# Reordering attention steps 6 and 7, router ranking and the first pair's chain in a one-core tower kernel

## The chip, the cores and the metric

The kernel runs on one core of one Trainium2 chip. The metric is the device time of one execution in microseconds; the median of several runs counts. The core's engines each work through a queue of their own in order: TensorE (PE, with PEld for its weight loads), VectorE (DVE), ScalarE (ACT), GpSimd (POOL) and SyncE (SP), which issues the transfers. They wait for each other by semaphores, written out by hand in this kernel. "Line L1478" is a line of the kernel before.

## What is computed

64 sequences of 125 frames of 256 features become 8 tokens each (blocks of 16 frames), so 512 tokens of 256. Then, all in float32:

```
h = layernorm(concat(conv, std, max) @ proj) + pos                      # tokens
h = h + attn(layernorm(h))        # S1 = k1'v1/n, S2 = k2'v2/n, 16 heads; y = q S1 mean(v2) g1 + sum(S1*S2) g2
                                  #     + q S2 mean(v1) g3 + q (S1*S2) g4; layernorm; @ Wo + bo
x = layernorm(h); s = x @ w_router                                       # one score for each token
h = h + where(rank(s) < 6 of 8, gelu(x @ w_block), x)                    # top 6 tokens of each sequence
u = layernorm(h)
x1 = u + spiral_conv(layernorm(u)); h = h + x1 + silu(layernorm(x1) @ w1 + b1) @ w2 + b2
out = h + (h @ CB.T) * SCB / 127 + bias
```

## The kernel before

The 512 tokens are four tiles of 128 tokens (16 sequences of 8), and the tiles go in two pairs, 0 and 1. A first part, up to about 103 us, reads `x`, transposes it on TensorE, runs the convolution and the pooling; the change does not touch it. The second part is attention, the router block, the spiral convolution, the MLP and the last linear layer.

Attention goes in eight steps n = 0 to 7: a tile and one half of its heads each, so steps 4 to 7 belong to pair 1. A step is a chain over three engines. TensorE forms the per-sequence products S (`s_step`, L1463, 64 records in psA); ScalarE masks and copies them to `smix` (`smix_step`, L670, two activations at L678); VectorE multiplies S1 and S2 (`s12_step`, L997); TensorE applies the queries (`query_step`, L1483, 64 records); VectorE picks each token's own sequence out (`pick_sequence`, L1005) and adds the parts into `y` (`own_sequence`, L1013 and L1015). `s_step(n)` waits for `pick_sequence(n-1)`, because they share the banks of psA; `query_step(n)` waits for both `smix` and `s12` of n.

Between the steps of pair 1 stand the later stages of pair 0: output projection (`wo_linear`, `wo_residual` L1022), the transposes of `h` for the router (`T_FFN`), `raw_scores` (L1508), `ffn_linear` (L1517), `score_linear` (L1521), which puts the eight scores of a sequence before each token, the ranking (`router_select`, L1050), `gelu` on ScalarE, `ffn_residual` (L1076) with the statistics for the next layernorm (`stats`, L906), `u_norm` (L1086), the transposes of that for the spiral convolution (`T_SPIRAL`), `spiral_filter` in two halves of 16 records (L1526), `spiral_back`, `spiral_residual` (L1110), `normalise(LN_MLP, 0)`, the transposes for the MLP (`T_MLP`, L1632), and the MLP itself: eight `w1_chunk`, of which chunk c+4 waits for the `silu` of chunk c, and `w2` behind the last.

GpSimd has, in this stretch, `expand_plain(3)`, then `diagonals` (L415), 16 small instructions that build the spiral's matrices, `residual_bo(1)` (L477, one 128x512 addition), and for each pair the additions L505, L508 and L511.

The order of every queue is the order of the calls at the end of each engine's block: ScalarE's L732 to L756, VectorE's L1184 to L1213, TensorE's L1599 to L1637. ScalarE holds one table of functions at a time; `preload` (L524) computes one element with a function to bring its table in early, so that a table load (ACT_TABLE_LOAD at L528) stands there. `stay_warm(bank, n)` (L1245) issues n transposes of the identity whose result nobody reads.

## Time and profile before

| | us |
|---|---|
| median of 3 runs | 247.67 |
| lowest, highest | 247.24, 250.33 |
| the profiled execution | 248.6 |
| its span, first to last instruction | 246.9 |
| TensorE busy | 216.1 |
| VectorE busy | 155.5 |
| ScalarE busy | 108.7 |
| GpSimd busy | 56.5 |

The span is what the trace covers; the execution's time is 1.7 us more. A busy TensorE is not TensorE at its best: its records are pipelined and their length changes with the granted clock, which the profile gives as a share of 2.4 GHz (0.50 is 1.2 GHz). The mean over the span is 0.951.

### The profile page before, as it was taken

How to read it: one execution, taken by the hardware profiler on the slowest of the kernel's cores; microseconds unless marked ns; L12 is line 12 of the kernel's file. 1: busy time of each engine (PE TensorE's matmuls, PEld its weight loads, DVE VectorE, ACT ScalarE, POOL GpSimd, SP SyncE). 2: the span in 40 equal slices, each digit the busy share in tenths (PEclk: the TensorE clock that was granted, in tenths of full speed). 3: DMA queues.
4: the chain of work that ended last, by engine and by line, in shares of the span. 5: the costliest groups of instructions: out<-in, count | busy, mean ns of one | idle time of the engine just before them, and what ended most of it. 6: DMA issues, size and time to landing. Idle time of an engine off the chain costs nothing.

```text
span 246.9 us, 4832 instructions
## 1 busy us (share of the span) xinstructions
PE 216.1 (88%) x2014; PEld 175.1 (71%) x2014; DVE 155.5 (63%) x292; ACT 108.7 (44%) x193; POOL 56.5 (23%) x102
## 2 busy tenths in 40 slices
PE   6869999999996999789798999952974989998994
PEld 6869998888885888676365456732663878897872
DVE  1405984999999999998565675678236170233214
ACT  0533676374266456313565129851312096117511
POOL 5000080000030000003895248960032000422011
PEclk9979999999999999999999999996599569999999
DMA  6999999999700000450000000000000000000101
GB/s 249 284 253 346 235 224 315 243 240 197 213 1 0 3 0 0 145 194 3 0 4 3 3 3 3 4 3 0 3 3 0 0 1 3 0 0 0 46 0 42
DMA packets 8559, 20.15 MB, mean 82 GB/s; under 512 B 1224, under 2 KB 6489, under 8 KB 7002
## 3 DMA queue, kind: packets, MB, share of 16 engines
q1 hardware_dynamic: 8503, 19.82, 29.9%
q8 instruction: 16, 0.26, 0.5%
q14 instruction: 6, 0.05, 0.1%
q10 hardware_dynamic: 34, 0.02, 0.0%
HBM read 19.31 MB, written 0.52 MB: 80 GB/s over the span
## 4 chain that ended last, share of the span: by engine, by line
PE 56%; DVE 22%; ACT 10%; DMA 5%; issue 5%; SPq 0%; ACTq 0%; DVEq 0%
PE psA L1305 9%; DMA region_x<-in_x 5%; PE psA L1414 5%; PE psA L1354 4%; PE psA L1552 4%; PE psA L1493 4%; DVE region_raw L816 3%; PE psA L1478 3%; PE psB L1552 3%; PE psA L1661 3%; PE psB L1293 3%; DVE trees L830 2%; PE psB L1534 2%; DVE trees L816 2%; ACT region_raw L562 2%
## 5 line engine op out<-in xcount | busy, mean ns | idle before, releaser
L1305 PE MATMUL psA<-region_wT,region_xT 128*128 128x256 f32 x256 | 60.7, 380 | 0.0
L1305 PEld LDWEIGHTS psA<-region_wT,region_xT 128*128 128x128 f32 x256 | 46.5, 191 | 5.1
L830 DVE TENSOR_TENSOR trees<-region_xT 128x1024 f32<-128x1024 f32 x16 | 19.0, 1219 | 12.7 <-ACT region_xT L549 12.7
L549 ACT ACTIVATE region_xT<-psB 128x512 f32<-128x512 f32 (+3 forms) x36 | 18.0, 545 | 19.3 <-PE psB L1293 19.3
L486 POOL TENSOR_TENSOR region_xT<-region_xT,mask_seq 128x512 f32<-128x512 f32 x8 | 8.8, 1129 | 50.0 <-DVE region_xT L983 50.0
L562 ACT ACTIVATE region_raw<-region_raw 128x2048 f32<-128x2048 f32 x8 | 15.3, 1917 | 9.6 <-DVE region_raw L864 9.6
L864 DVE SCALAR_TENSOR_TENSOR region_raw<-blocksum,region_xT 128x2048 f32<-128x2048 f32 x8 | 18.5, 2354 | 0.2
L816 DVE TENSOR_TENSOR region_raw<-region_raw 128x2048 f32<-128x2048 f32 (+2 forms) x12 | 16.8, 1400 | 0.3
L1293 PE MATMUL psB<-ident,region_x 128*128 128x128 f32 x96 | 14.7, 295 | 2.6 <-DMA region_x<-in_x 2.6
L678 ACT ACTIVATE trees<-psA,mask_head 128x512 f32<-128x512 f32 x16 | 10.1, 684 | 13.8 <-PE psA L1478 13.8
L1293 PEld LDWEIGHTS psB<-ident,region_x 128*128 128x128 f32 x96 | 12.8, 153 | 4.3 <-DMA region_x<-in_x 2.8
L816 DVE TENSOR_TENSOR trees<-trees 128x1024 f32<-128x1024 f32 (+1 forms) x16 | 15.3, 958 | 0.5
L997 DVE SCALAR_TENSOR_TENSOR trees<-trees,psA 128x512 f32<-128x512 f32 x8 | 5.5, 686 | 15.8 <-ACT trees L678 15.8
L528 ACT ACT_TABLE_LOAD x9 | 11.5, 1283 | 5.9 <-issue 5.8
L1493 PE MATMUL psA<-trees,region_wT 32*32 32x128 f32 x512 | 9.1, 295 | 5.4 <-DVE trees L997 5.4
L1493 PEld LDWEIGHTS psA<-trees,region_wT 32*32 32x32 f32 x512 | 6.4, 107 | 9.6 <-issue 8.9
L1362 PE MATMUL psB<-ident,region_x 128*128 128x128 f32 x44 | 7.8, 308 | 5.1 <-DVE region_x L1093 2.5
L1354 PE MATMUL psA<-proj_space,comb 128*128 128x256 f32 x48 | 10.8, 381 | 1.2 <-ACT comb L613 1.2
L1362 PEld LDWEIGHTS psB<-ident,region_x 128*128 128x128 f32 x44 | 5.6, 156 | 7.4 <-issue 3.3
L1552 PE MATMUL psA<-region_wT,region_raw 128*128 128x256 f32 x32 | 9.5, 450 | 1.5 <-ACT region_wT L639 1.5
L1354 PEld LDWEIGHTS psA<-proj_space,comb 128*128 128x128 f32 x48 | 9.0, 190 | 2.5 <-issue 1.4
L505 POOL TENSOR_TENSOR region_wT<-region_x,last_tok 128x512 f32<-128x512 f32 x2 | 2.5, 1272 | 35.2 <-DVE region_x L922 35.2
(214 smaller groups left out, 409.7 us busy)
## 6 DMA issues: line engine op xcount, KB each, us to landing
region_x<-in_x SPq DMA_DIRECT2D x5, 1024.0 KB, 16.0
region_raw<-in_L_tok_conv_w SPq DMA_DIRECT2D x4, 1024.0 KB, 13.1
diag_space<-in_x SPq DMA_DIRECT2D x2, 1024.0 KB, 19.6
region_raw<-in_L_attn_w SPq DMA_DIRECT2D x2, 1024.0 KB, 6.3
region_x<-in_x SPq DMA_DIRECT2D x1, 960.0 KB
proj_space<-in_L_tok_proj_w SPq DMA_DIRECT2D x1, 768.0 KB, 15.0
region_raw<-in_L_attn_Wk SPq DMA_DIRECT2D x2, 256.0 KB, 8.4
region_raw<-in_L_attn_Wv SPq DMA_DIRECT2D x2, 256.0 KB, 8.7
```

The lines of the kernel that those rows point to most:

```text
L549: last = nc.scalar.activation(dst[:, g0:g1, :, 0:n1], src[:, g0:g1, :, 0:n1], ACT.Copy)
L562: nc.scalar.activation(piece, piece, ACT.Square).then_inc(squared, 1)
L816: return V.tensor_tensor(out=buf[:, 0:n, :] if out is None else out, in0=buf[:, 0:n, :] if out is None else buf[:, 0, :], in1=buf[:, n:2 * ...
L830: made = tree(V.tensor_tensor(out=buf[:, 4 * half:4 * half + 4, :], in0=xT[:, i % 2, k:k + 4, :], in1=xT[:, i % 2, k + 4:k + 8, :], op=op))
L864: V.scalar_tensor_tensor(out=centred[:, ks, :], in0=blocksum[:, :].unsqueeze(1).to_broadcast([P, KB // 2, D]), scalar=-1.0 / KB, in1=xT[:, ...
L1293: last = T(psB[:, q % 4, (2 * k + dh) * P:(2 * k + dh + 1) * P], x_half(n // (QUADS // 2))[:, 2 * (q % (QUADS // 2)) + k, dh * P:(dh + 1) ...
L1305: last = M(psA[:, i % 2, 0:D], xT[:, i % 2, 2 * q + k, dh * P:(dh + 1) * P], wT[:, 2 * q + k, dh, :], start=(q == 0 and k == 0 and dh == 0 ...
L1354: last = M(psA[:, (3, 1)[pr], (t % 2) * D:(t % 2 + 1) * D], comb[:, c, t * P:(t + 1) * P], projT[:, c, :], start=(c == 0), stop=(c == 3 * ...
L1362: last = T(T_bank(s, pr)[:, (2 * hh + t) * P:(2 * hh + t + 1) * P], src[:, 2 * pr + t, hh * P:(hh + 1) * P], ident[:, :])
L1414: last = M((psA[:, 2 + t // 2, :] if out is None else out)[:, (t % 2) * D:(t % 2 + 1) * D], lhs[:, c, t * P:(t + 1) * P], rhs[:, c, :], st ...
L1493: last = M(psA[32 * r:32 * r + 32, g, 3 * P:4 * P], q[gg, hh, t * P + 32 * r:t * P + 32 * r + 32], s[gg, n % 2, r, :], start=(m == 0), sto ...
L1552: last = M(w1_bank(n)[:, 0:2 * P], w1[:, k, c * P:(c + 1) * P], uT[:, k, 2 * P * pr:2 * P * (pr + 1)], start=(k == 0), stop=(k == DH - 1))
```

## The change

On TensorE, `score_linear(pr)` gets a second matmul, identity times the two columns of scores, so that each token's own score lands beside the eight of its sequence; `score_linear(0)` goes ahead of `query_step(5)`. `s_step(6)`, `query_step(6)`, `s_step(7)` and `query_step(7)` stand closer together: 14 `stay_warm` transposes are put between the first two, 8 behind `s_step(7)`, then the transposes for the spiral convolution, and `query_step(7)` stands before the first half of `spiral_filter(0)` instead of behind it. The transposes for the MLP of pair 0 (L1632) keep their place in TensorE's queue, behind `ffn_linear(1)`.

On VectorE, the ranking is cut in two functions. `router_counts` copies scores and own scores, and takes for each tile one fused instruction for ties (equal, times `slot_lt`) and one for higher scores (greater, plus ties); `router_select` reduces them and makes the selections, with `keep[2]` straight from the rank. `router_counts(0)` stands ahead of `pick_sequence(5)`, `router_select(0)` behind it and ahead of `own_sequence(5)`. `ffn_residual` loses its statistics to `l1_stats`, which for pair 0 stands behind `pick_sequence(6)`. `l1_norm(0)` goes behind step 7, `spiral_residual(0)` ahead of `ffn_stats(1)`.

On ScalarE, the copy of `last_tok` comes over from VectorE, behind `gelu(0)`, and the table load for the root goes ahead of `smix_step(6)`. `smix_step(7)` goes ahead of the spiral's `evac_T`. The copy of pair 1's `T_FFN` transposes goes ahead of `ln_sqrt(LN_MLP, 0)`.

The diff, without the declarations of buffers and semaphores:

```diff
@@ -738,17 +738,19 @@
             smix_step(5)
             preload(ACT.Gelu_apprx_tanh)
             gelu(0)
+            act.wait_ge(cols_T, 2)
+            nc.scalar.activation(last_tok[:, :], psB[:, 1, 0:D], ACT.Copy).then_inc(last_tok_made, 1)
+            preload(ACT.Sqrt)
             smix_step(6)
-            preload(ACT.Sqrt)
             u_sqrt(0)
             ln_sqrt(LN_L1, 0)
+            smix_step(7)
             evac_T(T_SPIRAL, 0, 'L1_attn_ln_gamma', 'L1_attn_ln_beta')
-            smix_step(7)
             evac_T(T_WO, 1)
             ln_sqrt(LN_Y, 1)
             filtered(0)
+            evac_T(T_FFN, 1)
             ln_sqrt(LN_MLP, 0)
-            evac_T(T_FFN, 1)
             ln_sqrt(LN_FFN, 1)
             evac_T(T_MLP, 0, 'L1_attn_ln_gamma', 'L1_attn_ln_beta')
             preload(ACT.Gelu_apprx_tanh)
@@ -1047,24 +1049,31 @@
                 dve.wait_ge(score_made, pr + 1)
                 V.tensor_tensor(out=sc_rhs[:, part, :], in0=slot2(score[:, part]), in1=tok2(slot[:, :]), op=ALU.mult).then_inc(score_rhs, 1)
 
+            def router_counts(pr):
+
+                dve.wait_ge(score_all, pr + 1)
+                V.tensor_copy(sc_all[:, pr, :], psB[:, 2 + pr, 0:2 * NB + 2]).then_inc(sc_copied, 1)
+                dve.wait_ge(sc_copied, pr + 1)
+                tied, higher = (sc_t[:, n] for n in range(2))
+                for n, t in enumerate((2 * pr, 2 * pr + 1)):
+                    allsc, own = sc_all[:, pr, n * NB:(n + 1) * NB], sc_all[:, pr, 2 * NB + n:2 * NB + n + 1]
+                    V.scalar_tensor_tensor(out=tied[:, t, :], in0=allsc, scalar=own, in1=slot_lt[:, :],
+                                           op0=ALU.is_equal, op1=ALU.mult).then_inc(sc_tied, 1)
+                for n, t in enumerate((2 * pr, 2 * pr + 1)):
+                    allsc, own = sc_all[:, pr, n * NB:(n + 1) * NB], sc_all[:, pr, 2 * NB + n:2 * NB + n + 1]
+                    dve.wait_ge(sc_tied, t + 1)
+                    V.scalar_tensor_tensor(out=higher[:, t, :], in0=allsc, scalar=own, in1=tied[:, t, :],
+                                           op0=ALU.is_gt, op1=ALU.add).then_inc(sc_higher, 1)
+
             def router_select(pr):
+
                 part = slice(2 * pr, 2 * pr + 2)
-                dve.wait_ge(score_all, pr + 1)
-                allsc = sc_all[:, part, :]
-                V.tensor_copy(allsc, psB[:, 2 + pr, 0:2 * NB].rearrange("p (t j) -> p t j", t=2)).then_inc(sc_copied, 1)
-                dve.wait_ge(sc_copied, pr + 1)
-                own, higher, tied = (sc_t[:, n, part] for n in range(3))
-                step(V.tensor_tensor(out=own, in0=allsc, in1=tok2(slot[:, :]), op=ALU.mult))
-                step(V.tensor_reduce(out=sc_self[:, part], in_=own, axis=AX.X, op=ALU.add))
-                V.tensor_tensor(out=higher, in0=allsc, in1=slot2(sc_self[:, part]), op=ALU.is_gt)
-                step(V.tensor_tensor(out=tied, in0=allsc, in1=slot2(sc_self[:, part]), op=ALU.is_equal))
-                step(V.tensor_tensor(out=tied, in0=tied, in1=tok2(slot_lt[:, :]), op=ALU.mult))
-                step(V.tensor_tensor(out=higher, in0=higher, in1=tied, op=ALU.add))
-                step(V.tensor_reduce(out=rank[:, part], in_=higher, axis=AX.X, op=ALU.add))
-                V.tensor_scalar(sel[:, 0, part], rank[:, part], TOPK - 0.5, None, ALU.is_lt)
-                V.tensor_scalar(sel[:, 1, part], rank[:, part], TOPK - 0.5, None, ALU.is_gt).then_inc(sel_made, 1)
-                dve.wait_ge(sel_made, pr + 1)
-                V.tensor_tensor(out=keep[:, 2, part], in0=rs[:, part], in1=sel[:, 1, part], op=ALU.mult).then_inc(keep_step, 1)
+                dve.wait_ge(sc_higher, 2 * pr + 2)
+                V.tensor_reduce(out=rank[:, part], in_=sc_t[:, 1, part, :], axis=AX.X, op=ALU.add).then_inc(ranked, 1)
+                dve.wait_ge(ranked, pr + 1)
+                V.scalar_tensor_tensor(out=keep[:, 2, part], in0=rank[:, part], scalar=TOPK - 0.5, in1=rs[:, part],
+                                       op0=ALU.is_gt, op1=ALU.mult).then_inc(keep_step, 1)
+                V.tensor_scalar(sel[:, part], rank[:, part], TOPK - 0.5, None, ALU.is_lt).then_inc(sel_made, 1)
                 dve.wait_ge(keep_step, 3 * pr + 1)
                 V.tensor_scalar(keep[:, 0, part], keep[:, 2, part], 1.0, None, ALU.add).then_inc(keep_step, 1)
                 V.scalar_tensor_tensor(out=keep[:, 1, part], in0=mv[:, part, 0], scalar=-1.0, in1=keep[:, 2, part],
@@ -1076,10 +1085,14 @@
             def ffn_residual(pr):
 
                 dve.wait_ge(gelu_done, pr + 1)
+                dve.wait_ge(sel_made, pr + 1)
                 for t in (2 * pr, 2 * pr + 1):
                     dve.wait_ge(kept, t + 1)
-                    V.scalar_tensor_tensor(out=h[:, t, :], in0=g_act[:, t, :], scalar=sel[:, 0, t:t + 1], in1=h[:, t, :],
+                    V.scalar_tensor_tensor(out=h[:, t, :], in0=g_act[:, t, :], scalar=sel[:, t:t + 1], in1=h[:, t, :],
                                            op0=ALU.mult, op1=ALU.add).then_inc(h2_made, 1)
+
+            def l1_stats(pr):
+
                 dve.wait_ge(h2_made, 2 * pr + 2)
                 stats(LN_L1, pr, h)
 
@@ -1188,28 +1201,30 @@
             own_sequence(4)
             s12_step(5)
             router_scores(0)
+            router_counts(0)
             pick_sequence(5)
+            router_select(0)
             own_sequence(5)
-            router_select(0)
-            dve.wait_ge(cols_T, 2)
-            V.tensor_copy(last_tok[:, :], psB[:, 1, 0:D]).then_inc(last_tok_made, 1)
             s12_step(6)
             ffn_residual(0)
             pick_sequence(6)
+            l1_stats(0)
             own_sequence(6)
             u_norm(0)
             s12_step(7)
-            l1_norm(0)
             pick_sequence(7)
             own_sequence(7)
+            l1_norm(0)
             y_stats(1)
             wo_residual(1)
+            spiral_residual(0)
             ffn_stats(1)
-            spiral_residual(0)
             normalise(LN_MLP, 0, y, u)
             router_scores(1)
+            router_counts(1)
             router_select(1)
             ffn_residual(1)
+            l1_stats(1)
             u_norm(1)
             l1_norm(1)
             spiral_residual(1)
@@ -1521,7 +1536,8 @@
             def score_linear(pr):
                 pe.wait_ge(score_rhs, pr + 1)
                 M(psB[:, 2 + pr, 0:2 * NB], same_seq[:, :], sc_rhs[:, 2 * pr:2 * pr + 2, :].rearrange("p t j -> p (t j)"),
-                  start=True, stop=True).then_inc(score_all, 1)
+                  start=True, stop=True)
+                M(psB[:, 2 + pr, 2 * NB:2 * NB + 2], ident[:, :], score[:, 2 * pr:2 * pr + 2], start=True, stop=True).then_inc(score_all, 1)
 
             def spiral_filter(pr, parts=range(DH)):
 
@@ -1606,21 +1622,23 @@
             raw_scores(0)
             pe.wait_ge(kv_biased, 2 * TILES)
             ffn_linear(0)
+            score_linear(0)
             query_step(5)
-            score_linear(0)
             pe.wait_ge(last_rep, 1)
             for dh in range(DH):
                 last = T(psB[:, 1, dh * P:(dh + 1) * P], lastT[:, dh, :, :], ident[:, :])
             last.then_inc(cols_T, 1)
             s_step(6)
+            pe.wait_ge(vscaled, TILES)
+            stay_warm(psB[:, 3, :], 14)
             query_step(6)
-            pe.wait_ge(vscaled, TILES)
+            s_step(7)
+            stay_warm(psB[:, 3, :], 8)
             after_ln_T(T_SPIRAL, 0, y, un_made, 1)
-            s_step(7)
+            query_step(7)
             pe.wait_ge(diag_made, DH)
             pe.wait_ge(last_tok_made, 1)
             spiral_filter(0, (0,))
-            query_step(7)
             after_ln_T(T_WO, 1, y, y_made, STEPS)
             spiral_filter(0, (1,))
             wo_linear(1)
```

## Rows read from the trace of the kernel before

**Rows 1.** The page, part 2: TensorE's granted clock in 40 slices of 6.17 us.

```profile
PEclk9979999999999999999999999996599569999999
```

**Rows 2.** Windows: stretch, its length, busy us (records) by engine, granted clock, DMA.

```profile
164.20:168.40 4.20, 0.00 (x0) 0.00 (x0) 3.85 (x19) 2.75 (x4) 0.12 (x1) 0.96 0.00 0
168.50:178.00 9.50, 6.99 (x138) 4.59 (x139) 4.42 (x14) 2.77 (x6) 0.00 (x0) 0.50 0.01 2
187.20:192.60 5.40, 1.92 (x14) 1.67 (x13) 4.19 (x15) 0.96 (x3) 1.26 (x1) 0.94 0.00 0
192.70:202.00 9.30, 8.34 (x24) 6.71 (x24) 4.45 (x21) 4.72 (x9) 0.00 (x0) 0.50 0.00 1
```

**Rows 3.** Chain that ended last, in order of time: start, us, engine, line.

```profile
150.33 0.44 PE psB L1362 x4
...
157.95 1.05 PE psB L1514 x8
159.00 1.83 PE psB L1414 x8
...
161.87 0.70 DVE trees L1005
...
168.46 1.53 PE psA L1493 x64
...
173.57 2.31 PE psA L1478 x64
...
179.51 1.01 PE psA L1493 x56
...
182.74 2.23 PE psB L1534 x16
184.97 1.82 PE psA L1414 x8
...
191.35 1.36 PE psB L1514 x8
192.71 3.62 PE psA L1414 x8
...
198.39 3.75 PE psA L1552 x8
...
203.95 1.73 PE psA L1552 x8
```

**Rows 4.** TensorE's timeline: start, us, line, records, idle before and releaser.

```profile
161.76 0.40 PE L1523 MATMUL psB<-sc_rhs,same_seq 128*128 128x16 f32 x2
162.01 0.42 PE L1613 MATMUL psB<-ident,region_raw 128*128 128x128 f32 x2
162.71 1.48 PE L1478 MATMUL psA<-region_wT,region_xT 32*32 32x256 f32 x64 [0.28 <-DVE trees L1005]
```

**Rows 5.** VectorE: lines L1048 and L1015 (min/median/max ns), then its timeline.

```profile
L1048 DVE TENSOR_TENSOR sc_rhs<-score,slot x2: 176/250/325, 160.2 to 193.0; 128x16 f32<-128x16 f32 x2
...
L1015 DVE TENSOR_TENSOR region_x<-trees x8: 291/293/1314, 128.2 to 181.7; 128x128 f32<-128x128 f32 x8
...
163.15 1.31 DVE L1015 TENSOR_TENSOR region_x<-trees 128x128 f32<-128x128 f32 x1
...
167.64 0.68 DVE L997 SCALAR_TENSOR_TENSOR trees<-trees,psA 128x512 f32<-128x512 f32 x1
```

**Rows 6.** GpSimd's timeline: `residual_bo(1)`, behind the diagonals.

```profile
163.04 1.27 POOL L477 TENSOR_TENSOR region_x<-region_x,rows 128x512 f32<-128x512 f32 x1
```

**Rows 7.** ScalarE's timeline around step 6, the late root, and the MLP.

```profile
164.29 1.27 ACT L678 ACTIVATE trees<-psA,mask_head 128x512 f32<-128x512 f32 x2 [2.58 <-PE psA L1478]
...
190.52 0.30 ACT L629 ACTIVATE sd<-mv,eps 128x2 f32<-128x2 f32 x1 [4.91 <-DVE mv L912]
...
197.22 1.02 ACT L639 ACTIVATE region_wT<-psB,col 128x256 f32<-128x256 f32 x2 [5.74 <-PE psB L1362]
...
201.91 0.82 ACT L706 ACTIVATE region_xT<-psA,col 128x256 f32<-128x256 f32 x2
```

More of the change, by code:

```diff
@@ L164, in build_tower @@
         sc_rhs = sb("sc_rhs", [P, TILES, NB])
-        sc_t = sb("sc_t", [P, 3, TILES, NB])
-        sc_all = sb("sc_all", [P, TILES, NB])
-        sc_self = sb("sc_self", [P, TILES])
+        sc_t = sb("sc_t", [P, 2, TILES, NB])
+        sc_all = sb("sc_all", [P, PAIRS, 2 * NB + 2])
         rank = sb("rank", [P, TILES])
-        sel = sb("sel", [P, 2, TILES])
+        sel = sb("sel", [P, TILES])
         R = {n: rows[:, j, :] for j, n in enumerate(ROWS)}
@@ L227, in build_tower @@
         sc_copied = sem("sc_copied")
+        sc_tied, sc_higher, ranked = sem("sc_tied"), sem("sc_higher"), sem("ranked")
         hbo_made, wo_done, h1_made = sem("hbo_made"), sem("wo_done"), sem("h1_made")
```

## Prediction

> **What bounds the kernel now.** I read the page first: its row of TensorE's granted clock shows full speed nearly everywhere except in slices 28, 29, 32 and 33 of 40 [rows 1]. The thing to look for is what stands in front of those. The view of windows tells how much that is: from 164.2 to 168.4 us TensorE does nothing, and afterwards, until 178, the granted clock is 0.50, that is 1.2 GHz of 2.4; from 187.2 to 192.6 it works 1.92 of 5.40 us, and until 202 it is at 0.50 again [rows 2]. Each low stretch lasts about 10 us and follows a stretch with little work. The change edits exactly this part of the queues, so I take the chain of waits from 150 to 204 us [rows 3] and then ask each engine's timeline what holds it [rows 4 to 7].
>
> The first hole: `s_step(6)` follows `pick_sequence(5)` (161.87, 0.70) and ends at 164.2; ScalarE has masked its result at 164.29 + 1.27 = 165.56 [rows 3, 4, 7]. But `s12_step(6)` starts only at 167.64, because VectorE has in front of it the end of step 5 (L1015, 1.31 us), router selection and the copy of `last_tok` [rows 5]. `query_step(6)` starts at 168.46 at half clock. Next, `s_step(7)` stands behind the spiral transposes and starts at 173.57, and `query_step(7)` stands behind half a spiral filter and starts at 179.51 [rows 3]. The second hole: ScalarE's copy of pair 1's transposes stands behind the root for `LN_MLP`, which comes at 190.52 after 4.91 us of idling, so `raw_scores(1)` starts at 191.35 and `ffn_linear(1)` runs at half clock, 3.62 against 1.83 us for pair 0 [rows 3, 7].
>
> **The new queues, step by step.** Times are those of the trace up to 160.8; a full-clock price comes from an earlier instance of the same kind.
>
> *Score matmuls before `query_step(5)`.* `score_linear(0)` can start at 159.00 + 1.83 = 160.84, behind `ffn_linear(0)` [rows 3]: its input is ready at 160.2 + 0.33 [rows 5]. Its present price is the 0.25 us between its start, 161.76, and that of the transposes behind it [rows 4]; with the second matmul (identity times two columns) I take 0.50. `query_step(5)` moves from 160.84 to 161.34, `pick_sequence(5)` from 161.87 to 162.40, and `s_step(6)` ends 0.5 later, at 164.7. This is a loss of 0.5 us that the rest must pay for.
>
> *Ranking.* Before, thirteen small instructions, the scaling of `h` and the copy of `last_tok` filled the 3.2 us between the end of L1015, 164.46, and 167.64 [rows 5]. After: copy, two pairs of fused instructions, then (behind `pick_sequence(5)`) reduce, compare-and-multiply, two small ones and the scaling. The copy and the two pairs fit before 162.40: scores at 161.45, copy 0.2, each pair about 0.3 (small instructions step by 0.2 us; a pointer scalar adds under 0.1), so they end at 162.25. The rest starts at 163.1. Here GpSimd stands in the way. L1015 took 1.31 us and ended at 164.46, while its median is 0.29; GpSimd's `residual_bo(1)` ran from 163.04 for 1.27 us [rows 5, 6]. I read it as two SBUF inputs waiting for GpSimd. The compare-and-multiply reads `rank` and `rs`, so it meets the same wait, at 163.3, and ends at 164.5. The small ones end at 164.8, scaling `h` at 165.5, `own_sequence(5)` (0.46 + 0.29) at 166.2. The mask of step 6 (ScalarE) starts at 164.82, behind the table load that follows the `last_tok` copy (moved to ScalarE: 163.0, some 0.4, load and warm-up 1.45, together 164.8; hidden, with nothing to spare), and ends at 166.1. So `s12_step(6)` starts at 166.15 and `query_step(6)` at 166.95 instead of 168.46: gain 1.5.
>
> The Trainium skill, page SBUF — State Buffer, section Who interferes with whom, says that a VectorE instruction with two SBUF inputs blocks while GpSimd reads SBUF, and that whoever issues second waits for the whole instruction; the trace agrees (1.31 us against 0.29). By that rule the four fused instructions are at risk too; that is a rival below.
>
> *Clock.* Of the former 4.2 idle us, TensorE now works 14 warm-up transposes from 164.7 to 166.2 (four take 0.44 [rows 3], so 1.5), leaving 0.75 idle. `query_step(6)` then costs 1.06 rather than 1.53 (56 of the 64 records of query 7 took 1.01 at full clock [rows 3]): gain 0.5, it ends at 168.0.
>
> *Steps 6 and 7 next to each other.* From the end of `query_step(6)`: pick 0.7 with 0.15 of waits, `s_step(7)` 1.48 at full clock [rows 4] (2.31 before), masks 1.27 and `s12_step` 0.7 with waits: query 7 starts at 172.6, against 179.51. It starts 4.6 us after query 6 ended; before it was 9.5. Gain 4.9, sum 6.9. The first pair's chain in the gaps: `ffn_residual(0)` before the pick (till 167.6), `l1_stats(0)` after it (till 169.6), roots on ScalarE till 170.15 before its mask of step 7 at 170.45, `u_norm(0)` till 171.15, transposes at 171.25 behind 8 warm-up transposes (170.35 to 171.2). All end before 172.6, so these cost nothing; if `un_made` were late, each us beyond 171.9 would delay query 7.
>
> *After query 7.* It ends at 173.6 (before: 180.5). To the end of `wo_linear(1)`: half a filter 2.23, transposes 0.44, the other half 2.23, `wo_linear` 1.82, together 6.7; before, from 180.52 to 186.79, 6.3, as the first half had been done. Loss 0.5: `wo_linear(1)` ends at 180.4, sum 6.4 earlier. `own_sequence(7)` ends at 175.2, before 175.9, so the transposes don't wait.
>
> *Pair 1's scores.* `wo_residual(1)` and transposes take until 182.2; ScalarE now copies at once (0.6), and `raw_scores(1)` starts at 182.9, 2.5 after `wo_linear` (before 4.56). Gain 2.1, sum 8.5. `raw_scores` and `ffn_linear(1)` at full clock: 1.05 + 1.83 against 1.36 + 3.62, gain 2.1, sum 10.6; they end at 185.8. `spiral_residual(0)`, both stats, roots and `normalise` give `u` at 184.95, so the MLP transposes, which keep their place behind `ffn_linear(1)`, don't wait for it. Transposes 0.44 and ScalarE's copy 1.02: the first `w1_chunk` starts at 187.4 instead of 198.39, sum 11.0.
>
> *MLP.* At full clock four chunks take 3.46; but chunk 4 waits for the first `silu`, whose start lies 3.7 us behind the end of ScalarE's copy (two table loads and `gelu(1)`; 198.24 to 201.91 [rows 7]). So chunk 4 starts at 191.5 (end of copy 187.3 + 4.1, + 0.1), before at 203.95 [rows 3]: gain 12.4. Behind it nothing is changed, and TensorE ran at full clock without long waits: all of it moves by 12.4. Pair 1's residual (ends about 190.5) has 15 us of cover, so its shorter ranking gains nothing.
>
> **Sum:** 1.5 + 0.5 + 4.9 - 0.5 + 2.1 + 2.1 + 0.4 + 1.4 = 12.4. The span becomes 234.5; the profiled execution took 248.6, 1.7 above its span, so 236.2. Against the median of 247.67 the same gain gives 235.3. I take 235.8.
>
> **Rivals.**
> 1. *The clock falls again around 181 to 184.* There TensorE has only 0.44 of transposes and the tiny `raw_scores` in 3.1 us, before `ffn_linear(1)`. For it: the same stretch did so before [rows 2]. Against: that one was 5.4 us long. Price: `ffn_linear` 1.8, transposes and scores 0.7, first chunks 2.0, less the 0.65 wait for `silu`: 3.9. Time 239.7. Chance 0.12.
> 2. *The fused ranking is blocked by GpSimd*, which makes `diagonals` until 163.04 and then `residual_bo(1)` until 164.31. L1048 (two SBUF inputs) took 0.33 there and 0.18 in pair 1 [rows 5]. If one of the four still waits at 163.04, `pick_sequence(5)` starts at 164.4, not 162.4, and TensorE idles as long: up to 2.0, time 237.8. Below: nothing, if they fit between. I take nothing, as L1048 lost only 0.15 and the forecast leaves 0.15 before the pick. Chance 0.07.
> 3. *The clock stays low in both places*, the warm-ups not being enough for 168 to 178 (steps 0.5 + 0.9 + 0.5, filter 1.4): another 3.3 on top of rival 1, time 243.0, within 2%. Chance 0.06. This is also the case where the warm-ups don't do what they are for.
> 4. *Slower:* the clock falls at 181 to 184 and doesn't come back under the dense MLP work. Each us of full-clock work there costs one more; beyond 12.4 us of such work the kernel is slower. Both low stretches ended after 10 us [rows 2], so this needs two and a half times as long. If it lasted the whole 47 us left, the time would be near 280. Chance 0.03.
>
> **Chances and range.** The forecast has 0.72. The 2% line, which about bounds what can be told from no change, is 242.7: the forecast and rivals 1 and 2 lie on the faster side, 0.91; part of rival 3 lies there too but small errors may add up elsewhere, so faster 0.90, same 0.07, slower 0.03. The range goes from 233.6 (my waits of 0.1 to 0.2 each too long, and the quicker base) to 240.2 (rival 1 with the profiled run's base).
>
> **What would show it.** Right: `query_step(6)` near 167 and `query_step(7)` near 172.6; granted clock 1.00 from 164 to 200; `wo_linear(1)` ending near 180.4; 2.5 us from there to `raw_scores(1)`; `ffn_linear(1)` in 1.8; an idle of about 0.6 before chunk 4; the span from chunk 4 to the end still 42.95. Wrong: a clock near 0.5 anywhere behind 168; a long instruction among the four fused ones; ScalarE's mask of step 6 waiting behind a table load; transposes of the spiral later than 171.9.

## The result and the profile after

The changed kernel takes 236.71 us (median of 4 runs, 235.33 to 238.73) where the kernel before takes 248.25 (247.24 to 250.33 over 4); the ratio is 0.9531, with a 95% interval of 0.9434 to 0.9628. Here and below, ratios and intervals leave out executions more than 1.5% above the fastest of the same kernel, while medians are of all executions. The profiled execution took 236.24 us and its span is 234.5, against the forecast's 236.2 and 234.5.

The row of TensorE's granted clock in the page, which answers [rows 1], has no low slice from 160 us on:

```profile
PEclk9988999999999999999999999999999999999999
```

The chain that ended last, in order of time (start, us, engine, line), answers [rows 3]. Lines have moved: L1529 is `raw_scores`, L1429 `ffn_linear` or `wo_linear`, L1007 `pick_sequence`, L678 the mask, L999 `s12_step`, L1508 `query_step`, L1493 `s_step`, L1550 the filter, L1568 `w1_chunk`:

```profile
157.78 1.05 PE psB L1529 x8
158.83 1.83 PE psB L1429 x8
...
162.10 0.67 DVE trees L1007
...
164.49 1.28 ACT trees L678 x2
165.79 0.70 DVE trees L999
166.62 1.07 PE psA L1508 x52
...
168.56 1.50 PE psA L1493 x60
...
172.27 1.06 PE psA L1508 x52
...
176.22 2.23 PE psB L1550 x16
178.45 1.82 PE psA L1429 x8
...
182.76 1.05 PE psB L1529 x8
183.82 1.83 PE psA L1429 x8
...
188.46 0.20 ACT scratch L528
...
191.32 1.99 PE psA L1568 x8
```

Read it from the top. Query 6 starts at 166.62 directly behind mask (164.49) and `s12_step` (165.79), no longer behind a ranking; query 7 starts at 172.27, with only the mask and `s12_step(7)` between it and `s_step(7)` (168.56); the filter follows query 7. `raw_scores(1)` at 182.76 and `ffn_linear(1)` in 1.83 stand where 191.35 and 3.62 stood. The link at 188.46, a warm-up element on ScalarE behind a table load, is new on the path: chunk 4 of `w1`, at 191.32, now waits for the first `silu`. TensorE's own timeline (start, us, line, records, idle before it and releaser) shows this wait and the warm-ups:

```profile
164.32 1.75 PE L1264 MATMUL psB<-ident 128*128 128x128 f32 x14
166.62 1.06 PE L1508 MATMUL psA<-trees,region_wT 32*32 32x128 f32 x64 [0.55 <-DVE trees L999]
...
187.29 1.96 PE L1568 MATMUL psA<-region_wT,region_raw 128*128 128x256 f32 x8 [0.86 <-ACT region_wT L639]
...
191.32 1.99 PE L1568 MATMUL psA<-region_wT,region_raw 128*128 128x256 f32 x8 [0.34 <-ACT region_xT L706]
```

In windows of the same trace (stretch, length, busy us of PE, PEld, DVE, ACT and POOL, granted clock, DMA), which answer [rows 2], the clock is 1.00 in both sparse places, the second of which has 2.09 busy us of 3.20:

```profile
165.00:170.00 5.00, 3.57 (x139) 2.45 (x137) 4.48 (x14) 1.24 (x4) 0.00 (x0) 1.00 0.01 3
...
181.00:184.20 3.20, 2.09 (x15) 1.81 (x16) 3.13 (x12) 1.19 (x3) 1.26 (x1) 1.00 0.00 0
```

The comparison is best made from an anchor. Up to `raw_scores(0)` the two kernels do the same, yet that instruction starts at 157.95 before, 157.78 after, and between 157.24 and 161.37 in the variants below, because the first 100 us (input transfers, convolution) vary between executions. From its start on, the stages lie as follows, in us behind it, all by TensorE's timeline:

| | query 6 | query 7 | raw_scores(1) | first w1_chunk | chunk 4 | last instruction |
|---|---|---|---|---|---|---|
| before | 10.51 | 21.49 | 33.40 | 40.44 | 45.84 | 88.95 |
| after | 8.84 | 14.49 | 24.98 | 29.51 | 33.54 | 76.72 |
| after, a second profile (f1_after_again) | 8.86 | 14.51 | 25.00 | 29.52 | 33.56 | 76.79 |

So 12.2 us are gained behind the anchor, all of it before chunk 4, and two profiles of the same kernel agree within 0.1 us. Single executions, which differ by 2 us and more, don't compare as finely. "Behind the anchor" below means this measure.

### The profile page after: what moved, and what is told of

It is laid out like the page before. It is cut to its first block, busy times and chain, and to the rows that moved or that the text cites. A ratio compares the mean times of both kernels' runs of the same rounds, so it can differ in the third digit from the quotient of the medians.

```text
span 234.5 us, 4877 instructions
## 1 busy us (share of the span) xinstructions
PE 210.6 (90%) x2040; PEld 171.3 (73%) x2040; DVE 153.9 (66%) x285; ACT 108.9 (46%) x194; POOL 56.0 (24%) x102
## 4 chain that ended last, share of the span: by engine, by line
PE 54%; DVE 20%; ACT 14%; DMA 5%; issue 5%; SPq 0%; ACTq 0%; DVEq 0%
PE psA L1320 10%; DMA region_x<-in_x 5%; PE psA L1429 5%; PE psA L1369 5%; PE psA L1493 4%; DVE region_raw L818 4%; PE psA L1508 3%; PE psA L1679 3%; ACT trees L678 3%; DVE trees L832 3%; DVE trees L818 2%; PE psA L1568 2%; PE psB L1308 2%; ACT region_raw L562 2%; DVE region_raw L866 2%
## 5 line engine op out<-in xcount | busy, mean ns | idle before, releaser
L1320 PE MATMUL psA<-region_wT,region_xT 128*128 128x256 f32 x256 | 61.7, 385 | 0.0
L1320 PEld LDWEIGHTS psA<-region_wT,region_xT 128*128 128x128 f32 x256 | 47.3, 194 | 5.4
L1308 PE MATMUL psB<-ident,region_x 128*128 128x128 f32 x96 | 13.6, 280 | 2.6 <-DMA region_x<-in_x 2.6
L1308 PEld LDWEIGHTS psB<-ident,region_x 128*128 128x128 f32 x96 | 11.8, 144 | 4.3 <-DMA region_x<-in_x 2.8
L678 ACT ACTIVATE trees<-psA,mask_head 128x512 f32<-128x512 f32 x16 | 10.1, 684 | 10.2 <-PE psA L1493 10.2
L999 DVE SCALAR_TENSOR_TENSOR trees<-trees,psA 128x512 f32<-128x512 f32 x8 | 5.5, 688 | 11.6 <-ACT trees L678 11.6
L1508 PE MATMUL psA<-trees,region_wT 32*32 32x128 f32 x512 | 8.5, 278 | 2.5 <-DVE trees L999 2.4
L1508 PEld LDWEIGHTS psA<-trees,region_wT 32*32 32x32 f32 x512 | 6.0, 103 | 6.1 <-issue 5.6
L911 DVE BATCH_NORM_STATS2 st<-region_x 128x6 f32<-128x256 f32 x26 | 9.7, 416 | 0.3
L486 POOL TENSOR_TENSOR region_wT<-region_xT,mask_seq 128x512 f32<-128x512 f32 x8 | 8.5, 1095 | 5.7 <-DVE region_xT L985 5.7
L535 ACT ACTIVATE region_wT<-psB 128x512 f32<-128x512 f32 x12 | 6.4, 616 | 7.0 <-PE psB L1289 7.0
L425 POOL TENSOR_TENSOR pos<-pos,rows 128x256 f32<-128x256 f32 x1 | 1.8, 1757 | 32.0 <-DMA pos<-in_L_tok_pos_table 32.0
```

The source lines that it names most:

```text
L486: last = nc.gpsimd.tensor_tensor(out=vx[t % 2][:, 0::3, j, :], in0=vv, in1=mask_seq[:, j:j + 1].unsqueeze(2).to_broadcast([P, 2, D]), op=A ...
L678: last = nc.scalar.activation(d[:, :, :, m, :], ps[:, :, :, m, :], ACT.Copy, scale=mask_head[:, m:m + 1])
L1308: last = T(psB[:, q % 4, (2 * k + dh) * P:(2 * k + dh + 1) * P], x_half(n // (QUADS // 2))[:, 2 * (q % (QUADS // 2)) + k, dh * P:(dh + 1) ...
L1320: last = M(psA[:, i % 2, 0:D], xT[:, i % 2, 2 * q + k, dh * P:(dh + 1) * P], wT[:, 2 * q + k, dh, :], start=(q == 0 and k == 0 and dh == 0 ...
L1508: last = M(psA[32 * r:32 * r + 32, g, 3 * P:4 * P], q[gg, hh, t * P + 32 * r:t * P + 32 * r + 32], s[gg, n % 2, r, :], start=(m == 0), sto ...
```

## The experiments

### The warm-ups taken out

```diff
-            stay_warm(psB[:, 3, :], 14)
             query_step(6)
             s_step(7)
-            stay_warm(psB[:, 3, :], 8)
```

> The changed kernel without its 14 and 8 warm-up transposes; nothing else differs. Theory A (the prediction's clock term, and its third rival): the warm-ups are what holds the clock through steps 6 and 7. Without them TensorE idles from 164.3 to 166.6, the granted clock falls to 0.50 somewhere between 165 and 170 for about 10 us, queries 6 and 7, step 7 and half of the filter run at half speed: about 3.3 us more, span near 237.8. Theory B: putting steps 6 and 7 next to each other and the earlier query_step(6) are enough, since the idle pieces (2.3, 0.9, 1.4 us) are much shorter than the 4.2 us of before: the clock stays at 1.00 and the span within 0.5 us of 234.5.

Median 239.6 us (4 runs), ratio to the kernel before 0.968 (0.938 to 0.998). Behind the anchor query 6 lies at 8.85, query 7 at 15.39 (0.90 later than after), chunk 4 at 35.83 and the end at 79.02 (2.30 later). The windows of its trace:

```profile
164.50:168.50 4.00, 1.06 (x64) 0.76 (x64) 3.52 (x9) 1.27 (x2) 0.00 (x0) 0.98 0.00 0
168.50:171.50 3.00, 2.93 (x67) 1.73 (x68) 2.21 (x9) 0.95 (x3) 0.00 (x0) 0.50 0.02 5
...
173.00:185.00 12.00, 10.41 (x126) 9.33 (x127) 6.84 (x25) 2.74 (x7) 3.77 (x3) 1.00 0.01 1
185.50:188.50 3.00, 3.00 (x12) 2.45 (x11) 0.44 (x4) 0.08 (x1) 0.00 (x0) 0.50 0.00 0
```

The clock does fall behind the stretch in which TensorE works 1.06 of 4.00 us, against theory B, that it stays. This is the only profile with the short ranking and without the warm-ups; the nine with both show a clock of 1.00 from 160 to 178 us. That speaks for the warm-ups as what holds the clock, as far as one profile can. But the clock is back after 3.4 us, not 10: only `s_step(7)` (2.37 against 1.48 us) and the spiral transposes pay, 0.9 us, not 3.3. The other 1.4 us are a second low stretch from 185.4 on, in `ffn_linear(1)`. Its gaps are those of the changed kernel; that the missing warm-ups caused it as well is not shown. In the four executions the mean granted clock was 0.978, 0.982, 0.962 and 0.968, against 0.970 to 0.999 in ten executions of the changed kernel.

### The late root put back

```diff
-            spiral_residual(0)
             ffn_stats(1)
+            spiral_residual(0)
...
-            evac_T(T_FFN, 1)
             ln_sqrt(LN_MLP, 0)
+            evac_T(T_FFN, 1)
```

> The changed kernel with the second hole put back: ScalarE takes the root for LN_MLP before the copy of pair 1's router transposes, and VectorE takes the statistics for the router before the spiral residual, both as before. The wait alone: the root comes near 183.9, the copy ends near 184.6, raw_scores(1) starts near 184.7 instead of 182.76, which is 1.95 us. Theory A (the prediction): the stretch with little work is then as long as before (about 5.4 us) and the clock falls again, so ffn_linear(1) and the first chunks of w1 run at half speed: 3.9 more, span near 240.4. Theory B: TensorE has been busy enough before that the clock stays: only the 1.95, span near 236.5.

Median 240.34 us (4 runs), ratio 0.9745 (0.963 to 0.986). TensorE's timeline and the windows:

```profile
185.01 1.05 PE L1529 MATMUL psB<-router_col,region_wT 128*128 128x1 f32 x8 [2.75 <-ACT region_wT L636]
185.93 3.57 PE L1429 MATMUL psA<-wblk,region_wT 128*128 128x256 f32 x8
```

```profile
181.00:185.90 4.90, 1.54 (x12) 1.31 (x13) 4.05 (x15) 0.96 (x3) 1.26 (x1) 1.00 0.00 0
186.00:189.20 3.20, 3.20 (x9) 2.46 (x9) 0.33 (x2) 0.00 (x0) 0.00 (x0) 0.52 0.00 0
```

`raw_scores(1)` lies at 27.07 behind the anchor instead of 24.98: 2.1 us, as both theories had it. Behind 4.9 us with 1.54 busy, the clock falls and `ffn_linear(1)` takes 3.57 instead of 1.97. So in the profiled execution theory A is right that it falls; but it rises before `w1` starts, and the price is 1.7, not 3.9. The end lies at 80.46, 3.74 later: 2.1 of wait and 1.7 of clock.

### The old ranking

```diff
-            router_counts(0)
             pick_sequence(5)
-            router_select(0)        # fused, own score from a second matmul
             own_sequence(5)
+            router_select(0)        # the thirteen small instructions of before
```

> The changed kernel with the ranking of before: one score matmul, thirteen small VectorE instructions, all behind own_sequence(5). Theory A: own_sequence(5) meets residual_bo(1) on GpSimd and ends near 164.35, the ranking and the scaling of h take 2.85 more, s12_step(6) starts near 167.2 instead of 165.79: 1.4 us later, clock unchanged because the warm-ups cover the wait: span near 235.9. Theory B: the mask of step 6, ready at 165.76, and not the ranking sets the start: no difference. Theory C: 1.9 us of idling behind the warm-ups lets the clock fall: 4 us or more.

The words behind `#` are not in the code, and `score_linear` has its one matmul again. Median 240.97 us (2 runs). TensorE's timeline:

```profile
164.90 1.75 PE L1256 MATMUL psB<-ident 128*128 128x128 f32 x14
168.75 1.15 PE L1500 MATMUL psA<-trees,region_wT 32*32 32x128 f32 x64 [2.10 <-DVE trees L1000]
170.77 2.37 PE L1485 MATMUL psA<-region_wT,region_xT 32*32 32x256 f32 x64 [0.88 <-DVE trees L1008]
```

Query 6 lies at 10.19 behind the anchor instead of 8.84: 1.35 us, theory A's number to 0.05, so the ranking and not the mask alone sets it once the ranking is long. But theory C came as well, at less than half its price: behind 2.10 us of idling, and in spite of the 14 warm-ups, `s_step(7)` takes 2.37 us. The filter is back at full clock, and query 7 lies 2.77 later, the end 3.02. Of the ranking's 3.0 us in this execution about 1.7 are the clock's.

### Query 7 behind half of the filter

```diff
-            query_step(7)
             spiral_filter(0, (0,))
+            query_step(7)
```

> The changed kernel with query_step(7) behind the first half of spiral_filter(0), as before. Theory A: the half filter starts at 172.6, when its input is copied, query 7 at about 174.9 instead of 172.27 and ends near 175.9; the own sequence takes 1.5 more, TensorE idles for it, and wo_linear(1) ends near 182.1 instead of 180.29: span 1.8 longer, 236.3. Theory B: the filter has to be done anyway and fills the place, so under 0.5 us.

Median 242.05 us (2 runs). TensorE's timeline:

```profile
176.07 1.07 PE L1508 MATMUL psA<-trees,region_wT 32*32 32x128 f32 x64
178.71 0.65 PE L1377 MATMUL psB<-ident,region_x 128*128 128x128 f32 x4 [1.57 <-DVE region_x L1017]
...
186.87 3.61 PE L1429 MATMUL psA<-wblk,region_wT 128*128 128x256 f32 x8
```

Query 7 lies at 17.34 behind the anchor and the transposes behind it wait 1.57 us for its own sequence. `raw_scores(1)` is 2.2 us later (1.8 expected: theory A). In this execution the clock also fell under `ffn_linear(1)` (3.61 us), behind the same gaps as in the changed kernel; with that the end lies 3.85 later, and 1.7 of it isn't the order's.

### GpSimd's addition moved, late and early

Late: `residual_bo(1)` behind the addition L508 of pair 0.

```diff
             diagonals(1)
-            residual_bo(1)
             for pr in range(PAIRS):
                 ...
+                if pr == 0: residual_bo(1)
```

> The changed kernel with GpSimd's residual_bo(1) moved behind the addition L508 of pair 0, so that it no longer runs beside the ranking. Theory A: the compare-and-multiply falls from 1.30 to about 0.16 us, but s12_step(6) keeps its start, because the mask of step 6 is ready only at 165.76: span within 0.2 us of 234.5. Theory B: the stall sets the path, and the kernel gains about 1 us.

Median 236.03 us (4 runs), ratio 0.956 (0.948 to 0.964). First the changed kernel's VectorE and GpSimd, then VectorE of this variant:

```profile
161.29 0.38 DVE L1060 SCALAR_TENSOR_TENSOR sc_t<-sc_all,slot_lt 128x8 f32<-128x8 f32 x2
161.59 0.52 DVE L1065 SCALAR_TENSOR_TENSOR sc_t<-sc_all,sc_t 128x8 f32<-128x8 f32 x2
...
162.87 1.30 DVE L1074 SCALAR_TENSOR_TENSOR keep<-rank,rs 128x2 f32<-128x2 f32 x1
```

```profile
162.87 1.27 POOL L477 TENSOR_TENSOR region_x<-region_x,rows 128x512 f32<-128x512 f32 x1
```

```profile
162.52 0.16 DVE L1075 SCALAR_TENSOR_TENSOR keep<-rank,rs 128x2 f32<-128x2 f32 x1
...
165.44 0.69 DVE L1000 SCALAR_TENSOR_TENSOR trees<-trees,psA 128x512 f32<-128x512 f32 x1 [1.06 <-ACT trees L679]
```

The compare-and-multiply falls from 1.30 to 0.16 us, and nothing else moves: VectorE now waits 1.06 us for the mask, `s12_step(6)` starts 8.02 behind the anchor (after: 8.01), the end lies at 76.68 (76.72). The stall is real and was fully covered: theory A.

Early: `residual_bo(1)` ahead of the last three diagonals.

```diff
                 for t in range(NB):
+                    if dh == 1 and t == NB - 3: residual_bo(1)
...
-            residual_bo(1)
```

> The changed kernel with residual_bo(1) ahead of the last three diagonals, so that it runs from about 161.1 to 162.4, beside the four fused ranking instructions. Theory A (second rival of the prediction): one of them, with two SBUF inputs, waits until about 162.4, pick_sequence(5) starts near 163.2 instead of 162.07, and everything behind is about 1.1 us later: span near 235.6; the compare-and-multiply is short again. Theory B: what held the compare-and-multiply was its inputs or something else than GpSimd: the fused ones keep 0.4 to 0.5 us a pair, and 1.3 us stays at the compare-and-multiply.

Median 237.68 us (2 runs). GpSimd and VectorE:

```profile
160.61 1.26 POOL L479 TENSOR_TENSOR region_x<-region_x,rows 128x512 f32<-128x512 f32 x1
```

```profile
160.76 1.48 DVE L1061 SCALAR_TENSOR_TENSOR sc_t<-sc_all,slot_lt 128x8 f32<-128x8 f32 x2
...
163.22 0.17 DVE L1075 SCALAR_TENSOR_TENSOR keep<-rank,rs 128x2 f32<-128x2 f32 x1
```

The first fused pair takes 1.48 instead of 0.38 us: its first instruction lasts 1.14 us, until 161.90, and GpSimd's addition ends at 160.61 + 1.26 = 161.87. The compare-and-multiply is short. Here the stall has no cover: `s_step(6)` is 0.89 later and the end 0.94, at 77.66. This is the prediction's second rival, made to happen: the same 1.3 us cost nothing behind `pick_sequence(5)` and 0.9 ahead of it.

### The gelu table ahead of the copy

```diff
-            evac_T(T_MLP, 0, ...)
             preload(ACT.Gelu_apprx_tanh)
+            evac_T(T_MLP, 0, ...)
             gelu(1)
```

> The changed kernel with ScalarE's load of the gelu table ahead of its copy of the MLP transposes, in its 1.98 us of idling there. Theory A: the first silu starts 1.45 us earlier, chunk 4 of w1 no longer waits: 0.35 us gained, span near 234.15. Theory B: the load delays the copy (if the roots before it come later than seen), and nothing or a loss of up to 0.5 results.

Median 236.11 us (4 runs), ratio 0.953 (0.946 to 0.960). ScalarE:

```profile
185.36 1.28 ACT L528 ACT_TABLE_LOAD   x1
...
187.32 1.02 ACT L639 ACTIVATE region_wT<-psB,col 128x256 f32<-128x256 f32 x2 [0.45 <-PE psB L1377]
...
190.49 0.82 ACT L706 ACTIVATE region_xT<-psA,col 128x256 f32<-128x256 f32 x2
```

The load fits into ScalarE's idling (it still waits 0.45 us for the transposes), the first `silu` comes 1.5 us earlier (31.5 against 33.0 behind the anchor), chunk 4 lies at 33.05 behind the anchor instead of 33.54 and the end at 76.14: 0.6 us. The medians don't tell this from the changed kernel's.

### Parts done alone on the kernel before

Only 36 warm-up transposes between `s_step(6)` and `query_step(6)`:

```diff
             s_step(6)
+            pe.wait_ge(vscaled, TILES)
+            stay_warm(psB[:, 3, :], 36)
             query_step(6)
-            pe.wait_ge(vscaled, TILES)
```

> The kernel before with 36 warm-up transposes (3.9 us) between s_step(6) and query_step(6), in its 4.2 us of idling, and nothing else. Theory A: the idling is what lets the clock fall at 168; with it filled the clock stays at 1.00 to at least 178; query 6, transposes, step 7 and half the filter gain 0.5 + 0.5 + 0.9 + 1.4: span near 243.6, while the second low stretch stays. Theory B: identity transposes don't keep the clock, or the fall has another cause: span 246.9.

Median 246.97 us (8 runs), ratio 0.9992 (0.994 to 1.005). The windows, then TensorE's timeline:

```profile
164.00:169.00 5.00, 4.81 (x100) 4.50 (x99) 4.62 (x21) 2.75 (x4) 0.02 (x1) 1.00 0.00 0
169.30:172.00 2.70, 0.00 (x0) 0.00 (x0) 2.59 (x9) 0.48 (x2) 0.00 (x0) 1.00 0.03 6
172.50:175.00 2.50, 2.50 (x68) 1.17 (x66) 0.00 (x0) 1.02 (x2) 0.00 (x0) 0.58 0.00 0
```

```profile
172.10 0.66 PE L1362 MATMUL psB<-ident,region_x 128*128 128x128 f32 x4 [2.87 <-DVE region_x L1093]
...
190.34 1.87 PE L1514 MATMUL psB<-router_col,region_wT 128*128 128x1 f32 x8 [2.75 <-ACT region_wT L636]
...
197.88 1.97 PE L1552 MATMUL psA<-region_wT,region_raw 128*128 128x256 f32 x8 [0.97 <-ACT region_wT L639]
```

The clock stays at 1.00 through query 6, which costs 1.06 (was 1.52). But the next hole, 2.87 us without any work, comes before the spiral transposes, and behind it the clock is down after all, from 172.9 to 176.3. The end lies at 87.44 behind the anchor, 1.5 us earlier and not 3.3. Even that isn't all the filled hole's: `raw_scores(1)` lies at 32.68 instead of 33.40, 0.7 earlier, and the other 0.8 come from the second low stretch, which here ends before `w1` starts, so that the first `w1_chunk` takes 1.97 instead of 3.75 us. The ratio shows no difference. Filling one hole helped little where another followed: theory A's mechanism, a fifth of its size.

Only the edit of the second hole:

```diff
-            ffn_stats(1)
             spiral_residual(0)
+            ffn_stats(1)
...
-            ln_sqrt(LN_MLP, 0)
             evac_T(T_FFN, 1)
+            ln_sqrt(LN_MLP, 0)
```

> The kernel before with only the edit of the second hole: ScalarE copies pair 1's router transposes ahead of the root for LN_MLP, and VectorE takes the spiral residual ahead of the router's statistics. The wait of 2.75 us shrinks to 0.7, so raw_scores(1) lies 31.3 us behind raw_scores(0) instead of 33.40. Theory A (the prediction: the sparse stretch is what brings the clock down): the clock holds and 3.9 more are gained, end 82.9 behind raw_scores(0) instead of 88.95. Theory B: the clock falls there in spite of it, and only the wait is gained, end 86.9.

Median 243.74 us (2 runs), ratio 0.986 (0.973 to 0.999). TensorE:

```profile
183.32 3.66 PE L1534 MATMUL psB<-region_wT,diag_space 128*128 128x256 f32 x16
...
191.68 1.05 PE L1514 MATMUL psB<-router_col,region_wT 128*128 128x1 f32 x8 [0.69 <-ACT region_wT L636]
192.59 1.97 PE L1414 MATMUL psA<-wblk,region_wT 128*128 128x256 f32 x8
```

`ffn_linear(1)` runs at full clock (1.97), as theory A had it, and the first `w1_chunk` lies at 37.47 instead of 40.44. But `raw_scores(1)` lies at 32.95, later than the 31.3 expected: in this execution a low stretch came under the filter and `wo_linear` instead (half a filter 3.66). The end lies at 84.67: 4.3 us of the 6.0. That `ffn_linear(1)` kept the clock is seen in this one profile, in which the clock had been low just before; whether the edit alone holds it there is not shown.

### Two more attempts on the gaps

The second half of the filter cut around `wo_linear(1)`, with the gelu table ahead:

```diff
-            spiral_filter(0, (1,))
+            spiral_filter(0, (1,), range(0, 3))
             wo_linear(1)
-            spiral_back(0)
+            spiral_filter(0, (1,), range(3, NB))
             after_ln_T(T_FFN, 1, h, h1_made, 4)
+            spiral_back(0)
```

> The changed kernel with the gelu table ahead as in b3_gelu_table, and with the second half of spiral_filter(0) cut: its first three shifts (58% of its columns) cover the copy of the T_WO transposes, wo_linear(1) comes next, then the other five shifts while VectorE adds the residual, then pair 1's router transposes, then spiral_back(0). Theory A: wo_linear(1) ends 0.95 us earlier, the MLP transposes start 0.9 earlier, chunk 4 of w1 lies 32.1 us behind raw_scores(0) (changed kernel: 33.54) and the end 75.2 (76.72): 1.5 us faster than the changed kernel. Theory B: spiral_residual(0) and its statistics, now behind a later spiral_back, arrive too late for the MLP transposes, and the gain is only that of the table, 0.5.

Median 236.11 us (4 runs), ratio 0.954 (0.946 to 0.962). TensorE:

```profile
181.34 1.05 PE L1529 MATMUL psB<-router_col,region_wT 128*128 128x1 f32 x8
...
184.79 0.66 PE L1377 MATMUL psB<-ident,region_x 128*128 128x128 f32 x4 [0.56 <-DVE region_x L924]
...
186.81 3.65 PE L1568 MATMUL psA<-region_wT,region_raw 128*128 128x256 f32 x8 [0.94 <-ACT region_wT L639]
```

`wo_linear(1)` ends 1.2 us earlier and `raw_scores(1)` lies at 23.82 (24.98), but the MLP transposes wait 0.56 us for `normalise` and come only 0.44 earlier: theory B for more than half of it. And the clock fell just there (the first two chunk pairs take 3.65 and 1.89 us). Over the 10.2 us before `w1` TensorE is busier than in the changed kernel (8.67 against 8.01 us), but in the last 3.7 of them it is less busy, 2.30 against 2.93. The end lies at 77.58. No gain is shown.

Warm-ups in the three remaining gaps, with the gelu table ahead:

```diff
             spiral_back(0)
+            stay_warm(psB[:, 0, :], 6)
             after_ln_T(T_FFN, 1, h, h1_made, 4)
+            stay_warm(psB[:, 0, :], 5)
             raw_scores(1)
             ...
             score_linear(1)
+            stay_warm(psB[:, 0, :], 6)
```

> The changed kernel with the gelu table ahead of the copy of the MLP transposes (as in the run b3_gelu_table) and with 6, 5 and 6 warm-up transposes in TensorE's three gaps between spiral_back(0) and the first w1_chunk (0.7, 0.7 and 0.9 us). The low clock stretches seen behind these gaps in single executions of other variants (granted clock down for some 3.4 us, costing 1.4 to 1.8 us) came in some executions and not in others. Theory A: the gaps cause them; filled, no execution falls there, and the mean granted clock is above 0.995 in all, the slowest execution of the changed kernel (span 237.0, clock 0.970) has no like, and the median is about 236.0 or a little below. Theory B: they depend on something else, and the spread stays. From raw_scores(0) to chunk 4 of w1 I expect 33.05 us, to the end 76.1.

> The changed kernel once more, unchanged, for the spread of its executions beside that of the variant with filled gaps (d1_warm_gaps). Theory A (the gaps in front of the MLP let the clock fall now and then): among six executions at least one or two show a mean granted clock of 0.98 or less and a span 1.5 us or more above the lowest of the same clock; the variant with filled gaps had fewer. Theory B: the spread is the same in both, and comes from the first 100 us. From raw_scores(0) to the end I expect 76.7 us where the clock holds, 78.4 where it falls once.

The variant: median 235.85 us (7 runs, 235.15 to 239.22), ratio 0.954 (0.948 to 0.960), mean granted clock 0.990 to 1.000 in all seven; its profile, whose first part was long (anchor at 161.37), has chunk 4 at 33.05 and the end at 76.13 behind the anchor. The changed kernel once more: 237.29 us (6 runs, 236.21 to 238.57), ratio 0.962 (0.951 to 0.973), clocks 0.984 to 0.992, and 0.970 to 0.999 in the earlier four. This leans to theory A of both, as the variant had no execution under 0.990. But the long execution of the variant had a clock of 0.993 and owed its 237.5 us of span to the first part, and in the changed kernel's profile of this run both low stretches (clock 0.984) lie in the first 100 us. So where the executions without a profile lost their clock isn't known, and the two causes can't be parted. How often they lost it can be estimated: the mean is 0.999 in the late addition's profile, which has no fall before its last us, and 0.992 in the changed kernel's, which has one of 3.4 us. By that each of the variant's seven had about one fall at most, and the changed kernel's ten had up to four.

The two sets also come from different chips, and the kernel before had a median of 248.37 us beside the variant and 249.38 beside the changed kernel, so of the 1.4 us between 235.85 and 237.29 some 1.0 may be the chip's. The variant's median is the lowest of all versions, but only by 0.2 us against the late addition (236.03) and the table alone (236.11). In the traces its end, 76.13, is that of the table alone, 76.14: no gain of the added warm-ups is shown.

## Why the prediction was right

**The scores, ranking and step 6.** Forecast 1.5 us, query 6 at 166.95. It came at 166.62; less the 0.17 us by which the anchor was earlier, 0.16 off. Most of that is the pair of score matmuls: it delays `query_step(5)` by 0.37 us (from 2.82 to 3.19 behind the anchor; 0.16 with one matmul, under the old ranking), where 0.50 was taken. The stall of the compare-and-multiply came as written (162.87, 1.30 us), and the late addition showed that it is hidden. The table load ahead of the mask was hidden with 0.15 us to spare. The mask, not the ranking, sets `s12_step(6)`: right, but by little, since `own_sequence(5)` is done within 0.1 us of the mask, and with the old ranking query 6 came 1.35 later.

**Steps 6 and 7, the filter, `wo_linear`.** Forecast: query 7 at 172.6, `wo_linear(1)` ending at 180.4. Measured 172.27, 4.6 us after query 6 ended as forecast, and 180.27. With query 7 put back behind the filter, `raw_scores(1)` came 2.2 later (the term by itself would have been 1.8). That `s_step(7)` stands ahead of the spiral transposes was not tried by itself.

**The second hole.** Forecast 2.1 of wait and 2.1 of clock; the undone edit showed 2.1 and 1.7. The copy of the transposes and the first chunk came at 187.29 (187.4), chunk 4 at 191.32 (191.5) behind a wait for `silu` of 0.34 (0.6). From there to the end 43.2 us pass; the 42.95 of the prediction counts from chunk 4's link in the chain, and by TensorE's timeline, where it starts at 203.79, it was 43.1.

**The sum** of 12.4 against 12.2 behind the anchor and 12.4 of span. The median, 236.71, lies 0.9 above the 235.8 named, and the kernel's second set at 237.29. The first 100 us and the clock vary between executions, and how much of the 0.9 is due to each isn't shown.

**What was wrong with the clock.** The prediction said "Each low stretch lasts about 10 us" and priced its rivals by it: 3.9 us for a fall at 181 to 184, 3.3 for one at 168. Both stretches of before did last that long, but they are not a unit. In the variants of the changed kernel the falls between 160 and 230 us lasted 3.4 us (no warm-ups twice, late root, query 7 behind, split filter) or 6.8 (old ranking), and cost 0.9 (no warm-ups), 1.4 to 1.7 (under `ffn_linear(1)`) and 1.7 us (old ranking). The step that failed is the duration read from two cases. Each of these had another hole inside the low stretch (2.51 and 0.96 us), but that doesn't explain it: with the 36 warm-ups the second stretch, behind the same hole of 2.75 us, lasted 6.8 and not 10.2. What sets the duration stays open.

Whether a fall before the MLP is as rare as the 0.12 given can't be told. Of eight profiles with the changed kernel's gaps in that place (after twice, and the runs without warm-ups, with the old ranking, with query 7 behind, and the three with the addition or the table moved) two show one, and none of the two of the changed kernel itself. It is cheaper than said, and the time stays in the range either way.

**The rivals.** The blocked fused ranking was real at 0.9 us when the addition was made to coincide, against "up to 2.0". In the two profiles of the changed kernel neither the first rival, nor the third (both places low), nor the slower case occurred; without its warm-ups both places were low, for 2.3 us in all where 3.9 + 3.3 had been priced.

## What to carry to other kernels

Where a queue hands work to other engines and waits, put the long dependent chain first and let the other work fill its waits: here 12 us came from the new order together with a shorter ranking (1.35 us of wait) and 22 warm-up transposes (0.9 us in one trace), and one of the waits (ScalarE for the root of `LN_MLP`) stood in front of a copy that had been ready for 2 us. A hole on TensorE costs its length and, in some executions, 0.9 to 1.7 us more by the clock where this was low for 3.4 or 6.8 us; filling one hole brought only 0.7 us where another followed it. Measure such edits from an anchor inside the trace: two profiles agreed within 0.1 us behind it, where whole executions differ by 2 and more.

## What the runs showed of the hardware

The granted clock fell behind 2.87 us with no work at all (the 36 warm-ups), and also behind stretches that were only partly empty: behind 4.0 us with 1.06 busy (no warm-ups), behind 4.9 with 1.54 busy (late root), and, with query 7 behind the filter, under `ffn_linear(1)` although the 3.8 us before it had 2.38 busy. The same gaps in front of `ffn_linear(1)` passed at 1.00 in six other profiles. And of the two profiles of the changed kernel only the second shows a fall at 78 us, in the part before the anchor, so it is not a matter of the program alone. At 0.50, `ffn_linear` takes 3.6 against 1.97 us by the timelines.

VectorE instructions with two SBUF inputs were held until GpSimd's addition beside them ended, however small they were themselves: 128x2 elements took 1.30 us beside one 128x512 addition and 0.16 without it, and 128x8 elements 1.14 against 0.23. The Trainium skill, page SBUF — State Buffer, section Who interferes with whom, states that such an instruction contends with a GpSimd instruction that reads SBUF, and that the one issued second is blocked until the first finishes. The two runs with the addition moved bear it out on both sides.
